# First blocks of a gated recurrence: the opening laid out anew, the last step stored on its own

## What was changed

The opening is reordered on all engines. The condition comes in one transfer from ScalarE's queue, ahead of W0, which now comes in four chunks along the contraction; the first block of x comes in two halves of eight steps. TensorE runs 48 products on a zeroed tile, then the first y by chunk and by half. The maximum over W0 is taken by chunk. The maximum and the scale of Wx are found on their own, after the first block's x1; the split of Wx is done half before the first step, half inside the first window. VectorE makes the low part of W0 in one operation from W0 itself, and GpSimd adds x to the first y. The later loads wait for earlier ones. In every window GpSimd's first output sum moves behind the fourth chunk of x1. At the end VectorE adds and transposes the last step alone, and it is stored in one transfer; the three steps before it are summed by GpSimd and stored behind it.

```diff
-            for j in range(NJ):
-                sp.dma_start(cond_r[G * j:G * j + G, :], cond_rows[j]).then_inc(cond_in, DMA)
-            load(0)
+            for half in range(2):
+                at = HALF * half
+                for j in range(NJ):
+                    sp.dma_start(x_in[G * j:G * j + G, 0, at:at + HALF],
+                                 x_rows[j][:, at:at + HALF, :]).then_inc(x_half[half], DMA)
+            sp.wait_ge(bias_clear, 1)
+            sp.dma_start(bias_r[0:128:G, :], bias.rearrange("(j c) -> j c", j=NJ)).then_inc(bias_in, DMA)
             for j in range(NJ):
                 sp.dma_start(wx_sb[G * j:G * j + G], weight_rows(wx)[j]).then_inc(wx_in, DMA)
-            sp.wait_ge(bias_clear, 1)
...
+            sp.wait_ge(x_half[1], NJ * DMA)
             load(1)
+            sp.wait_ge(wx_in, NJ * DMA)
+            load(2)
+            sp.wait_ge(x_loaded[1], NJ * DMA)
             for j in range(NJ):
                 sp.dma_start(wh_sb[G * j:G * j + G], weight_rows(wh)[j]).then_inc(wh_in, DMA)
-            load(2)
+            sp.wait_ge(x_loaded[2], NJ * DMA)
             load(3)
...
-            store(NB - 1, NQ - 1)
-            for q in range(NQ):
+            sp.wait_ge(o_last_step, 2)
+            sp.dma_start(out_rows[:, :, SEQ - 1], o_r[:, NQ - 1, QT - 1]).then_inc(o_stored[NQ - 1], DMA)
...
+            for j in range(NJ):
+                sp.dma_start(out_rows[j][:, SEQ - QT:SEQ - 1, :],
+                             o_r[G * j:G * j + G, NQ - 1, 0:QT - 1]).then_inc(o_stored[NQ - 1], DMA)
...
+            act.dma_start(cond_r[:, :], cond_rows).then_inc(cond_in, DMA)
+            for k in range(NC):
+                act.dma_start(w0_sb[:, k], w0.rearrange("(j k p) n -> k j p n", j=NJ, k=NC)[k]).then_inc(w0_in[k], DMA)
...
+            def scaled_wx(k):
+                if k == 0:
+                    act.wait_ge(dem_summed, 1)
+                nc.scalar.activation(w0_sq[:, k], wx_sb[:, k], ACT.Copy, scale=wup[:, 2:3]).then_inc(wx_hi_done, 1)
...
-                    if n == 0 and t in (0, 2, 4, 6):
-                        split_w(1, wx_sb, wx_hi, t // 2, wx_hi_done, 0)
                     if live(nxt) and t in (1, 3, 5, 7):
                         x1_high(nxt, t // 2)
+                    if n == 0 and t in (2, 4):
+                        high_w(2, wx_sb, wx_hi, t // 2 + 1, wx_hi_done)
+                        scaled_wx(t // 2 + 1)
...
             for k in range(NC):
+                act.wait_ge(w0_in[k], DMA)
...
+                high_w(0, w0_sb, w0_hi, k, w0_hi_done)
             act.wait_ge(bias_done, 1)
-            for c in range(NC):
-                add_bias(0, c)
+            xs_high(1, 0)
+            xs_high(1, 1)
+            add_bias(0, 0)
+            add_bias(0, 1)
+            xs_high(1, 2)
+            add_bias(0, 2)
+            xs_high(1, 3)
+            add_bias(0, 3)
+            for k in range(2):
+                high_w(2, wx_sb, wx_hi, k, wx_hi_done)
+                scaled_wx(k)
...
-                    if n == 0:
-                        w_low(wx_hi, wx_lo, c, wx_hi_done, wx_lo_done)
                     if live(nxt):
                         sum_x1(nxt, c)
                         x1_low(nxt, c)
-                    if c == 1:
-                        sum_out(n, 0)
+                    if n == 0 and c in (1, 2):
+                        w_low(wx_hi, wx_lo, c + 1, wx_hi_done, wx_lo_done)
+                sum_out(n, 0)
                 sum_out(n, 1)
...
-            for k in range(NC):
-                w_low(w0_hi, w0_lo, k, w0_hi_done, w0_lo_done)
+            for c in range(NC):
+                sum_x1(0, c)
             scale_x(1, 0)
...
+            w_low(wx_hi, wx_lo, 0, wx_hi_done, wx_lo_done)
+            w_low(wx_hi, wx_lo, 1, wx_hi_done, wx_lo_done)
...
-            sum_out(NB - 1, 3)
+            m, at = NB - 1, STEPS - QT
+            pool.wait_ge(h_turned, STEPS * NB)
+            after(pool, o_turned, NQ * m + 2)
+            nc.gpsimd.tensor_tensor(
+                o_t[:, 1, 0:(QT - 1) * 128].rearrange("p (t c b) -> p c t b", t=QT - 1, c=NC),
+                h_t[:, at:STEPS - 1].rearrange("p t c b -> p c t b"),
+                x1_t[:, m % 2, :, at:STEPS - 1, :], ALU.add).then_inc(o_summed, 1)
...
+            def scale_x0(half, c):
+                if c == 0:
+                    dve.wait_ge(x_turned, 2 * half + 2)
+                at = HALF * half
+                nc.vector.tensor_tensor(xs0[:, c, at:at + HALF], x_t[:, 0, c, at:at + HALF],
+                                        ys[:, c:c + 1, :].broadcast_to([128, HALF, B]),
+                                        ALU.mult).then_inc(xs0_done, 1)
+            def top_w0(k):
+                dve.wait_ge(w0_in[k], DMA)
+                nc.vector.tensor_reduce(wtop_c[:, 0, k:k + 1], w0_sb[:, k], AXIS.X, ALU.max,
+                                        apply_absolute_value=True).then_inc(wtop_step, 1)
+            def top_wx():
+                dve.wait_ge(wx_in, NJ * DMA)
+                nc.vector.tensor_reduce(wtop_c[:, 2, 0:1], wx_sb[:, :, :], AXIS.XY, ALU.max,
+                                        apply_absolute_value=True).then_inc(wxtop_step, 1)
...
+            def low_w0(k):
+                dve.wait_ge(w0_hi_done, k + 1)
+                nc.vector.scalar_tensor_tensor(w0_lo[:, k], w0_sb[:, k], wup[:, 0:1], w0_hi[:, k],
+                                               ALU.mult, ALU.subtract).then_inc(w0_lo_done, 1)
...
+            turn_x(0, 0)
+            turn_x(0, 1)
             for c in range(NC):
-                if c == 0:
-                    dve.wait_ge(x_turned, NQ)
-                nc.vector.tensor_tensor(xs0[:, c], x_t[:, 0, c], ys[:, c:c + 1, :].broadcast_to([128, STEPS, B]),
-                                        ALU.mult).then_inc(xs0_done, 1)
-            dve.wait_ge(bias_in, DMA)
-            nc.vector.transpose(bias_t[:, :, :].rearrange("p c b -> p (c b)"), bias_r[:, :]).then_inc(bias_done, 1)
-            dve.wait_ge(w0_in, NJ * DMA)
-            nc.vector.tensor_reduce(wtop_c[:, 0, 0:1], w0_sb[:, :, :], AXIS.XY, ALU.max,
-                                    apply_absolute_value=True).then_inc(wtop_step, 1)
+                scale_x0(0, c)
+            for k in range(NC):
+                top_w0(k)
+            turn_x(0, 2)
+            turn_x(0, 3)
+            top_turn(0, 2, wtop_step, 1 + NC)
...
-            def first_x1(c):
-                scale_y(0, c)
-                dve.wait_ge(yd_done, c + 1)
-                nc.vector.tensor_tensor(x1_t[:, 0, c], yd[:, c % 2], x_t[:, 0, c], ALU.add).then_inc(x1_done, 1)
-            first_x1(0)
-            dve.wait_ge(wtop_summed, 1)
-            nc.vector.tensor_scalar(wheld[:, :], sum_ps[:, 0:3], P_MIN, P_MAX, ALU.max, ALU.min).then_inc(wtop_step, 1)
+            scale_y(0, 0)
+            w_held(0, 2, wtop_step, 1)
+            w_power(0, 2, wtop_step, 4 + NC)
+            w_up(0, 2, wtop_step, 5 + NC)
...
+            nc.vector.tensor_scalar(ys_n[:, :, :].rearrange("p c b -> p (c b)"), ys_flat, wup[:, 1:2],
+                                    2.0 ** -(W_UP + 1), ALU.mult, ALU.mult).then_inc(ys_done, 1)
+            scale_y(0, 2)
+            low_w0(0)
+            scale_y(0, 3)
+            low_w0(1)
             max_block(1)
-            dve.wait_ge(wtop_step, 6)
...
+            low_w0(3)
             x1_up_of(1)
+            dve.wait_ge(bias_in, DMA)
+            nc.vector.transpose(bias_t[:, :, :].rearrange("p c b -> p (c b)"), bias_r[:, :]).then_inc(bias_done, 1)
...
             dem_scale(1)
+            top_wx()
+            turn_xwb(0, 0)
+            top_turn(2, 3, wxtop_step, 1)
+            turn_xwb(0, 1)
+            top_groups(2, 3, wxtop_step, 2)
+            max_block(2)
+            turn_xwb(0, 2)
+            turn_xwb(0, 3)
+            seed(0, 0)
+            w_held(2, 3, wxtop_step, 2)
+            w_power(2, 3, wxtop_step, 4)
+            w_up(2, 3, wxtop_step, 5)
...
+            m, last = NB - 1, STEPS - 1
+            dve.wait_ge(h_turned, STEPS * NB + 1)
+            dve.wait_ge(x1_done, NC * NB)
+            nc.vector.tensor_tensor(o_last[:, :].rearrange("p (c b) -> p c b", c=NC), h_t[:, last],
+                                    x1_t[:, m % 2, :, last, :], ALU.add).then_inc(o_last_step, 1)
+            dve.wait_ge(o_stored[NQ - 1], NJ * DMA * m)
+            dve.wait_ge(o_last_step, 1)
+            nc.vector.transpose(o_r[:, NQ - 1, QT - 1], o_last[:, :]).then_inc(o_last_step, 1)
+            dve.wait_ge(o_summed, NQ * NB)
+            nc.vector.transpose(o_r[:, NQ - 1, 0:QT - 1].rearrange("p t c -> p (t c)"),
+                                o_t[:, 1, 0:(QT - 1) * 128]).then_inc(o_turned, 1)
...
+            def first_y(half, c, k):
+                ps, at = xw_ps[c - 1] if c >= 2 else y_ps[c], HALF * half
+                pe.wait_ge(xs0_done, NC * half + k + 1)
+                mm = tile(ps[:, at * B:(at + HALF) * B], w0_sb, cols(xs0[:, k, at:at + HALF]), c, k,
```

(268 more changed lines are left out.)

## The computation

```python
# x (32, 512, 512); cond (32, 512); weight W0, Wx, Wh (512, 512); b (512,)
ys = cond / sqrt(512)
d = rsqrt(einsum('bi,io->bo', ys*ys, W0*W0) + 1e-8)
x1 = x + einsum('bsi,io->bso', x * ys[:, None, :], W0) * d[:, None, :]
xw = einsum('ntd,dh->nth', x1, Wx) + b
h = cond
for t in range(512):
    h = tanh(xw[:, t] + h @ Wh)
    out[:, t] = x1[:, t] + h
```

## Baseline

| what | before |
| --- | --- |
| time, median of 3 runs | 1174.26 us (1172.56 to 1175.79) |
| the profiled execution: time, span | 1173.52 us, 1171.5 us |
| mean granted TensorE clock | 0.996 of full speed |
| TensorE products busy | 1139.1 us (97%) |
| GpSimd, VectorE, ScalarE busy | 769.5 us, 698.7 us, 472.6 us |
| TensorE's share of the chain that ended last | 92% |
| share of the Wh products, of y, of xw in that chain | 37%, 27%, 28% |

### Profiler output for the unedited kernel

How to read it: one execution, slowest core, us unless ns; L and a number is a source line. 1 busy time by engine, 2 the same in 40 slices (tenths; PEclk the granted TensorE clock), 3 DMA queues, 4 the chain that set the end, 5 groups by cost and what they waited for, 6 DMA issues and landing times.

```text
span 1171.5 us, 64559 instructions
## 1 busy us (share of the span) xinstructions
PE 1139.1 (97%) x28912; PEld 896.0 (76%) x28912; DVE 698.7 (60%) x2315; ACT 472.6 (40%) x1037; POOL 769.5 (66%) x636
## 2 busy tenths in 40 slices
PE   5889999999999999999999999999999999999996
PEld 1268888888888888888888888888888888888874
DVE  5556666666656666666666666666666666665443
ACT  1453444443444343344444343444334444434431
POOL 0576676776677776676777667677667677666721
PEclk9999999999999999999999999999999999999999
DMA  9312222222222222222222222222222222211111
GB/s 200 64 43 56 64 67 66 59 71 58 60 69 71 59 66 62 60 69 66 64 59 68 56 66 66 69 61 69 58 58 73 67 58 66 66 32 29 39 39 47
DMA packets 148892, 74.51 MB, mean 64 GB/s; under 512 B 15876, under 2 KB 147080, under 8 KB 148616
## 3 DMA queue, kind: packets, MB, share of 16 engines
q1 hardware_dynamic: 148040, 69.34, 24.5%
q10 hardware_dynamic: 576, 1.05, 0.4%
HBM read 36.77 MB, written 33.55 MB: 60 GB/s over the span
## 4 chain that ended last, share of the span: by engine, by line
PE 92%; DVE 2%; POOL 2%; issue 1%; ACT 1%; DMA 1%; SPq 0%; POOLq 0%; DVEq 0%
PE z L759 37%; PE xw_ps L684 28%; PE y_ps L684 27%; DMA x_in<-in_x_dram 1%; POOL xs L369 0%; POOL x_t L358 0%; DVE x_t L427 0%; POOL wx_lo L352 0%; DVE xmax L441 0%; ACT h_r L288 0%; DVE h_t L543 0%; ACT x_hi L302 0%; POOL o_t L379 0%; DVE xs L596 0%; ACT x_s L304 0%
## 5 line engine op out<-in xcount | busy, mean ns | idle before, releaser
L759 PE MATMUL z<-wh_sb,h_t 128*32 128x128 f32 x16384 | 555.0, 273 | 7.1 <-DVE h_t L543 7.1
L759 PEld LDWEIGHTS z<-wh_sb,h_t 128*32 128x32 f32 x16384 | 492.0, 110 | 82.2 <-issue 22.4
L543 DVE STREAM_TRANSPOSE h_t<-h_r 128x128 f32<-128x128 f32 x512 | 159.7, 312 | 443.7 <-ACT h_r L288 443.7
L288 ACT ACTIVATE h_r<-z 128x128 f32<-128x128 f32 x512 | 141.2, 276 | 585.2 <-PE z L759 581.4
L362 POOL TENSOR_TENSOR x_lo<-x_s,x_hi 128x512 f16<-128x512 f32 x124 | 144.4, 1165 | 179.4 <-ACT x_s L304 179.4
L379 POOL TENSOR_TENSOR o_t<-h_t,x_t 128x512 f32<-128x512 f32 x128 | 164.0, 1281 | 110.6 <-DVE h_t L543 92.9
L684 PE MATMUL y_ps<-xs_hi,w_hi 128*32 128x512 f16 x2176 | 224.9, 379 | 0.0
L684 PE MATMUL xw_ps<-x_hi,wx_hi 128*32 128x512 f16 x1984 | 211.6, 379 | 0.0
L684 PE MATMUL xw_ps<-x_lo,wx_hi 128*32 128x512 f16 x1984 | 211.6, 379 | 0.0
L684 PE MATMUL xw_ps<-x_hi,wx_lo 128*32 128x512 f16 x1984 | 211.6, 379 | 0.0
L684 PE MATMUL y_ps<-xs_lo,w_hi 128*32 128x512 f16 x1984 | 211.2, 379 | 0.0
(11 more groups left out here) (80 smaller groups left out, 877.5 us busy)
## 6 DMA issues: line engine op xcount, KB each, us to landing
out_dram<-o_r SPq DMA_DIRECT2D x512, 64.0 KB, 1.8
x_in<-in_x_dram SPq DMA_DIRECT2D x448, 64.0 KB, 2.3
x_in<-in_x_dram SPq DMA_DIRECT2D x16, 256.0 KB, 9.6
w_sb<-in_L_cond_weight_dram ACTq DMA_DIRECT2D x4, 256.0 KB, 4.6
wx_sb<-in_L_cond_Wx_dram SPq DMA_DIRECT2D x4, 256.0 KB, 8.9
wh_sb<-in_L_cond_Wh_dram SPq DMA_DIRECT2D x4, 256.0 KB, 9.1
cond_r<-in_cond_dram SPq DMA_DIRECT2D x4, 16.0 KB, 3.6
bias_r<-in_L_cond_b_dram SPq DMA_DIRECT2D x1, 2.0 KB
```

Source lines behind the costliest of these rows:

```text
L288: nc.scalar.activation(h_r[:, t % 2], z[t % 2][:, 0:128], ACT.Tanh).then_inc(h_done, 1)
L543: nc.vector.transpose(h_t[:, t].rearrange("p c b -> p (c b)"), h_r[:, t % 2]).then_inc(h_turned, 1)
L759: mm = nc.tensor.matmul(z[t % 2][G * j:G * j + G, 0:128], h_t[:, (t - 1) % STEPS, k], wh_sb[:, k, 128 * j:128 * j + 128], start=False, sto ...
```

## Forecast, written ahead of the run

TensorE was taken to bound the windows, VectorE's order and the wait for x the opening. The opening was to give 11 us after a 1 us allowance, the end about 1 us: 12 us less, 1162 us, between 1157 and 1168.

## Measured

The kernel needs nearly the same time, 0.4% more.

The changed kernel takes 1178.49 us in the median (1176.72 to 1180.01), the kernel before 1173.16 us in the same runs (1172.2 to 1175.79): a ratio of 1.004, 95% interval 1.0033 to 1.0048. It is slower by 0.4%.

What follows compares the result with a forecast made beforehand.

Steps and rivals of the forecast that it cites:

- old durations: Opening: VectorE's new order, timed with operation durations from before, brings the first Wh products near 43 us, 12 us earlier.
- The wait for W0: Opening: the prediction names no such wait and no arrival time for W0; the only load wait named is x.
- The first half of x: Opening: issued first, it should be there near 7 us, where x landed only at 13.4 us.
- The first Wh products: End of the opening: expected near 43 us instead of 55.22 us, 12 us earlier.
- The four ScalarE operations on Wx: Ahead of the first step: the first tanh queues behind them, a cost of some 2 us.
- The first window's stalls: First window: stalls were about 4 us, of which about 2 us should go.
- The new order behind the sums for d: Opening: four x1 sums leave VectorE for GpSimd; part of the 12 us expected up to the first Wh products.
- The way to slower: Windows: moved output sum and later splits cost 31 windows half a microsecond each, 15.5 us, about 1178 us; slower chance 0.05.
- Storing the last step on its own: End: VectorE sums the last step alone, the other three summed earlier; last stores issued about 1 us sooner.

## Review

### Why the prediction was wrong

**The main cause.** The forecast was 1162 us, 12 us less than before; measured were 1178.49 us against 1173.16, 0.4% more. The kernel is slower because W0 arrives late, and W0 arrives late by the form of its four new transfers: each brings one chunk of the contraction, with the four row groups as its outermost dimension. The last chunk is first used at 27.44 us, against 8.25 us for the whole of W0 before, and the sums for d, the first y and all that follows wait for it. With the same chunks in transfers of 32 partitions the kernel took 1166.37 us, with W0 in four transfers by row group 1167.42 us; both are faster than before (0.9937 and 0.9947). With the chunk transfers alone the kernel before rose from 1173.73 to 1186.67 us.

In the traces the form costs 10.3 us: the span is 1174.8 us with it and 1164.5 us with transfers of 32 partitions. The last chunk comes 9.6 us later (27.44 against 17.83). Another 0.75 us is lost between the last chunk and the reading of the sums for d (4.16 us against 3.41): TensorE had waited 4.40 us for the chunk, and in this stretch its granted clock was 0.50, the lower level of 1.2 GHz, against 1.00.

Why this form is slow is read from the busy share of the DMA engines. Between 16 and 20 us, with W0, the second half of x and Wx awaited, they are 27% busy at 102 GB/s; with W0 in transfers of 32 partitions they are 90% busy or more in every slice of these 4 us, at 194 GB/s. The Trainium skill, "DMA: Bandwidth & Descriptors", section "Rules for kernel authors", states that an outermost dimension of size c below 16 confines a transfer to at most c engines. With c = 4 that is 25%, and the 27% of the trace fits it, though no view shows the engines one by one.

**The step that failed.** The prediction followed VectorE's order "with the old durations" and gave W0 no time of arrival; it looked at x as the only load in the way and did not ask what shape the new W0 transfers have. The wait for W0, put at nothing, lasts until 27.44 us. The first half of x, put near 7 us, came at 13.11 us, and at 7.09 us once W0 was in transfers of 32 partitions. In the kernel before, with only W0's form changed, x came at 26.77 instead of 13.46 us. So late W0 transfers delay the other queue too; that the parts of x on the engines busy with W0 were the late ones is likely, but not shown.

**The second error.** With W0's chunks in transfers of 32 partitions, the gain was 7.4 us (1173.73 to 1166.37), not 12. The first Wh products were put near 43 us and stood at 50.3 us. Up to the sums for d nothing was won: W0's sixteen transfers are issued only by 9.45 us and its last chunk is used at 17.83 us, so that the sums are read at 21.24 us, against 20.79 us before, although x was early. From there to the first Wh products the new order took 29.1 us against 34.3, 5.2 us less.

In this stretch the prediction followed VectorE and ScalarE and named no work of TensorE. Twelve of the sixteen parts of the first float32 xw stand behind the sum of the block maximum that VectorE delivers; that sum starts at 35.69 us after 4.1 us of waiting, and the 96 products behind it take 12.08 us. The clock is a part of that: it was 0.60 between 35.7 and 40 us, and at the 5.36 us that 48 such products took in the kernel before at full clock, 96 would take 10.7 us (an estimate). VectorE itself was some 2.2 us slower than the old durations (last section). No run took these terms away singly, so how they share the missing gain is open.

**What held.** The direction of three terms held, not their sizes. The four ScalarE operations on Wx ahead of the first tanh were put at 2 us; from the first Wh products to the first tanh it is 2.33 us in the changed kernel against 1.12 before, so 1.2 us more. The first window's stalls were to shrink by 2 us; from first to tenth tanh it is 19.72 us against 23.81, 4.1 us less. The new order behind the sums for d did win, but 5.2 us. The way to slower that the prediction named, the output sum moved behind the fourth chunk of x1, cost nothing: from the tenth tanh to the last state it is 1085.07 us against 1085.06. That this way was put at 1178 us, close to the measured time, is a coincidence.

**The end.** Storing the last step on its own was to give 1 us and costs about 0.5: from the last state to the end of the span it is 7.0 us against 6.46. The arithmetic was indeed moved forward: VectorE's last transpose ends 1.96 us after the start of the last state's transpose, against 2.40 us before. But the limit is SyncE's queue, which issues one transfer after another. After the third quarter's four stores it issued four more before, and now five: the last issue ends at 1173.10 us, 5.3 us after the last state, against 1169.71, 4.67 us after it. This is read from the traces; it was not tried alone.

The sum by the traces: first tanh 6.84 us later, first window 4.1 us shorter, windows unchanged, end 0.5 us longer, 3.3 us in the span. The medians of the time differ by 5.3 us: the profiled execution of the changed kernel, 1176.73 us, is among its fastest, and no trace shows where the other 2 us lie.

### What to carry to other kernels

When a load is cut anew, price its form and not only its bytes: look at the outermost dimension of each transfer, and after the change at the busy share of the DMA engines while the data is awaited. Here a share near a quarter with work pending went with four row groups outermost, and the transfers of the other queue were late as well. And follow a new order on every engine with a queue, the one that issues transfers too, before old durations are added up on the one that was busiest.

### What the runs showed of the hardware that was not expected

Two small VectorE operations lasted as long as the GpSimd sum beside them. In the changed kernel (timeline, 34 to 40 us):

```profile
35.61 1.28 POOL L391 TENSOR_TENSOR x_t<-yd,x_t 128x512 f32<-128x512 f32 x1 [34.35 <-DVE yd L561]
35.63 1.29 DVE L680 TENSOR_SCALAR wp<-wheld 128x2 int32<-128x2 int32 x1
...
37.79 1.31 POOL L391 TENSOR_TENSOR x_t<-yd,x_t 128x512 f32<-128x512 f32 x1 [0.90 <-DVE yd L561]
37.88 1.30 DVE L732 TENSOR_SCALAR ys_n<-ys,wup 128x128 f32<-128x128 f32 x1
```

In the kernel before, with GpSimd idle beside them:

```profile
29.41 0.16 DVE L641 TENSOR_SCALAR wp<-wheld 128x3 int32<-128x3 int32 x1
...
29.87 0.25 DVE L649 TENSOR_SCALAR ys_n<-ys,wup 128x128 f32<-128x128 f32 x1
```

The operation on two columns took 1.29 us and ends with GpSimd's sum, where the same step on three columns had taken 0.16 us; `ys_n` took 1.30 us and had taken 0.25. With W0 in transfers of 32 partitions the two again took 1.28 and 1.32 us. Not every small operation behaves so: one on a single column took 0.12 us at 34.12 us in the kernel before, inside a GpSimd subtraction that ran from 33.91 to 35.07 us. With the x1 sums on GpSimd, some 2.2 us (1.13 and 1.05) thus came back on VectorE's path; no run moved them back alone.
